# The order of TensorE's work and the place of two reciprocals in the MLP stage of a cross-conditioned transformer block

### What is the reference?

```python
h = _topk_cross_attn(_ln(x) * (1 + sc_mca) + sh_mca, context, ...)   # ends in  o @ w_co + b_co
x = x + h * g_mca
h = _ln(x) * (1 + sc_mlp) + sh_mlp
u = h @ w_m1 + b_m1
a, b = (u[..., :HID], u[..., HID:])
x = x + (jax.nn.silu(a) * b @ w_m2 + b_m2) * g_mlp
```

### What does the change do?

Two calls' places in the queues change; no instruction is added or taken away. On VectorE, the two steps of the division stand before the gated products 4 and 5 and not before 0 and 1, and the residual of batch b+1 stands after all eight gated products and not after four. On TensorE, all eight up projections come first, then the output product of batch b+1, then the down projection of batch b, then the transposes of batch b+1; before, the output product stood between up projections 3 and 4, and the transposes ahead of the down projection. Here H = 4, HC = 8, KC = 2, NT = 4.

```diff
@@ VectorE @@
                 def body(b, more):
 
-                    for j in range(H):
-                        if more and j < KC:
-                            divide_vector(dve, o, B + b + 1, j)
+                    for j in range(HC):
+                        if more and H <= j < H + KC:
+                            divide_vector(dve, o, B + b + 1, j - H)
                         glu(b, j)
                     n = J * b + NT
                     if more:
                         residual(b + 1, n, False)
                         n = n + NT
-                    for j in range(H, HC):
-                        glu(b, j)
                     dve.wait_ge(s_xb, at(2 * B + b + 1))
@@ TensorE @@
                 def body(b, more):
                     pe.wait_ge(t["hready"], at(KC * (b + 1)))
-                    for j in range(H):
+                    for j in range(HC):
                         up(b, j)
                     n = J * b + NT
                     if more:
                         output(b + 1, n, False)
                         n = n + NT
-                    for j in range(H, HC):
-                        up(b, j)
-                    if more:
-                        norm_tensor(pe, t, b + 1)
                     pe.wait_ge(s_gl, at(HC * (b + 1)))
                     for w in range(NT):
                         add_tensor(pe, a, n + w, w % 2, lambda k: uT[:, k, w * P:(w + 1) * P],
                                    lambda k: wm2[:, k, :], HC)
+                    if more:
+                        norm_tensor(pe, t, b + 1)
```

### What does the profiler show before the change?

How to read it: one execution, slowest core, us unless ns; L and a number is a source line. 1 busy time by engine, 2 the same in 40 slices (tenths; PEclk the granted TensorE clock), 3 DMA queues, 4 the chain that set the end, 5 groups by cost and what they waited for, 6 DMA issues and landing times. The chain is left out here.

```text
span 1801.0 us, 36070 instructions
## 1 busy us (share of the span) xinstructions
PE 1412.6 (78%) x10454; PEld 786.2 (44%) x10454; DVE 1288.5 (72%) x6089; ACT 1029.3 (57%) x1509; POOL 1043.7 (58%) x1002
## 2 busy tenths in 40 slices
PE   6787755887453888888888888888888888259998
PEld 3454533675321444444444444444444444125555
DVE  2444434444776999999999999999999996325542
ACT  1232220343012899999999999999999997011111
POOL 0122221113133888998989989889989888234400
PEclk8898885999665899999999999999999999669999
DMA  5666675563225122222222222222222221221200
GB/s 165 184 211 212 189 217 109 132 133 96 96 93 157 32 55 54 54 54 55 53 54 54 54 54 54 54 54 55 58 56 55 55 55 67 103 93 61 102 8 16
DMA packets 240641, 158.15 MB, mean 88 GB/s; under 512 B 145591, under 2 KB 206653, under 8 KB 239933
## 3 DMA queue, kind: packets, MB, share of 16 engines
q1 hardware_dynamic: 240446, 155.95, 32.1%
HBM read 85.38 MB, written 70.53 MB: 87 GB/s over the span
## 5 line engine op out<-in xcount | busy, mean ns | idle before, releaser
L1070 DVE MAX8 cand<-S 128x8 f32<-128x101 f32 (+1 forms) x4096 | 761.9, 248 | 12.3 <-DVEq L1130 8.4
L1186 ACT ACTIVATE W<-psB 128x512 f32<-128x512 f32 (+1 forms) x832 | 467.9, 638 | 71.7 <-PE psB L1259 70.2
L1025 POOL TENSOR_SCALAR N<-S,next 128x1601 bf16<-128x1601 f32 x256 | 411.9, 1609 | 42.7 <-DVE next L1091 22.8
L1029 POOL TENSOR_SCALAR N<-N 128x1601 bf16<-128x1601 bf16 x256 | 390.9, 1527 | 49.2 <-POOL N L1025 39.6
L1168 ACT COPY S<-psS 128x1601 f32<-128x1601 f32 x256 | 389.8, 1523 | 42.0 <-PE psS L1234 30.7
L1256 PE MATMUL psB<-Q,K 99*128 99x512 bf16 (+1 forms) x832 | 320.2, 385 | 31.6 <-POOL N L1029 25.6
L1259 PE MATMUL psB<-negbig,N 128*128 128x128 bf16 (+1 forms) x3328 | 323.0, 219 | 0.0
L1234 PE MATMUL psS<-K,Q 96*128 96x512 bf16 (+1 forms) x1024 | 223.3, 341 | 114.0 <-ACT S L1168 96.6
L1259 PEld LDWEIGHTS psB<-negbig,N 128*128 128x128 bf16 (+1 forms) x3328 | 259.7, 99 | 99.5 <-issue 1.1
L1272 PE MATMUL psO<-W,VO 128*32 128x512 f32 x1536 | 205.4, 607 | 0.7 <-ACT W L1186 0.7
L368 POOL TENSOR_TENSOR Pt<-R,Pt 128x512 bf16<-128x512 f32 (+1 forms) x56 | 58.8, 1049 | 205.6 <-DVE Pt L362 205.6
(11 more groups left out here) (121 smaller groups left out, 1905.2 us busy)
## 6 DMA issues: line engine op xcount, KB each, us to landing
K<-kc_d SPq DMA_DIRECT2D x64, 300.2 KB, 3.0
oc_d<-OL SPq DMA_DIRECT2D x256, 64.0 KB
odd<-oc_d SPq DMA_DIRECT2D x24, 512.0 KB, 4.5
kc_d<-Pt SPq DMA_DIRECT2D x24, 384.0 KB, 3.8
vc_d<-vhc SPq DMA_DIRECT2D x4, 1664.0 KB, 7.0
VO<-vc_d SPq DMA_DIRECT2D x64, 104.0 KB, 3.5
cs<-in_ctx_dram SPq DMA_DIRECT2D x4, 1536.0 KB
kc_d<-Pt SPq DMA_DIRECT2D x24, 256.0 KB, 4.1
```

The costliest lines, as they stand in the source:

```text
L1025: nc.gpsimd.tensor_scalar(N[r][w][:, 0:LC], S[r][w][:, 0:LC], -1.0, next8[r][:, w, 7:8], ALU.mult, ALU.add).then_inc(s_half, 1)
L1029: nc.gpsimd.tensor_scalar(N[r][w][:, 0:LC], N[r][w][:, 0:LC], FAR, 0.0, ALU.min, ALU.max).then_inc(s_pick, 1)
L1070: run = nc.vector.max(cand[:, w, 8 * c:8 * c + 8], S[r][w][:, c * RUN:min(LC, (c + 1) * RUN)])
L1186: nc.scalar.activation(W[0:rows[kt], slot(k, kt), :], psB[bank(k, j)][0:rows[kt], :], ACT.Exp).then_inc(s_e, 1)
```

### How long did it take before?

| | us |
|---|---|
| median of 3 executions (lowest, highest) | 1801.54 (1795.81, 1802.66) |
| profiled execution, its time | 1802.79 |
| profiled execution, span | 1801.0 |
| first up projection of the MLP stage starts at | 1576.72 |
| first up projections of the turns of batches 1, 2, 3 start at | 1649.56, 1701.09, 1752.68 |
| first pair of tiles of one up projection with nothing to wait for: from start to start of the next | 3.43 |
| output products of the first three turns: last one is over, and the next up projection starts, at | 1620.06, 1671.60, 1723.19 |

### What was predicted before the run?

A ring through GpSimd's sums set the turns; TensorE would become the limit, 0.7 us more per turn. Two such turns and a last gain of 9.0 give 7.5 us, less about 5 for the clock: 1798.5 us, range 1792 to 1805.

### Faster or slower?

The kernel now needs 0.66% less time.

The kernel became faster: 1788.91 us (1783.66 to 1790.46) against 1800.80 us (1795.81 to 1802.66), a ratio of 0.9934 with a 95% interval of 0.9910 to 0.9959, or 11.9 us. The profiled execution took 1783.66 us, with a span of 1781.9 us. Run again later, beside the kernel before on another chip, it took 1787.00 us against 1803.28 us, a ratio of 0.9916 (0.9898 to 0.9934).

The account below looks back on a forecast made before the run.

Parts of the forecast that it names:

- a ring sets the turns: MLP turns: GpSimd's sums release reciprocals, then output product, norm and GpSimd's next sums; the change leaves these links as they are.
- filling TensorE's idle 20 us in the first turn: First turn, behind the reciprocals: four more up projections fill TensorE's 20.07 us, and the output product still ends near 1620.1.
- the down projection's third product needs a PSUM buffer that VectorE frees only after the residual, the norm and GpSimd's bias addition: Down projection: buffer free at 1629.8, two products done at 1627.1, so TensorE waits about 3.3 us.
- The clock's cost: TensorE behind the 3.3 us wait: a lower granted clock in each of three turns, about 5 us lost.
- The strongest way to the other side: Open wait for hT also drops TensorE's clock: another 5 us, time near 1805; no chance of its own, slower overall 0.05.
- TensorE becomes the limit: Later turns: next reciprocal waits for gated product 3, at 1655.7 instead of 1654.97, 0.7 us more per turn.
- The price of the exposed transposes: Behind the down projection: transposes and hT, no longer hidden by it, cost TensorE 1.3 + 1.7 us.
- the prediction's own terms: Output product's end to next up projection: 14.1 + 3.3 + 3.0 = 20.4 us instead of 29.4, a last gain of 9.0.

### Why was the prediction wrong?

The main cause of the outcome: four up projections, 4 x 3.43 = 13.7 us of TensorE's work, are no longer left behind the last output product. Room for them was in the first turn, where TensorE had stood idle for 20.1 us for the reciprocals and now stands for 7.1; between two later output products there are eight up projections in either order. So the change pays once, at the end: from the last output product to the end the kernel takes 67.0 us and not 79.7. With the old order put back in the third turn alone, TensorE stood idle for 15.7 us in that turn, the time to the end was 79.5 us again, and the kernel took 1796.0 us, where the kernel before, run beside it, took 1794.1. The new place of the transposes is part of the gain: with them put back ahead of the down projection, the stage was only 2.0 to 4.6 us shorter than before, and not 11.6 to 13.8.

- **That a ring sets the turns, so that the change doesn't shorten them, was right.** Output product, norm, GpSimd's sums with their transfers, reciprocals, output product: from one to the next it took 51.4 to 51.6 us before and 51.9 to 52.2 us after. With one of the three sums left out, the reciprocals no longer waited, and the stage took 211.3 us and not 225.2 to 225.6.
- **That filling TensorE's idle 20 us in the first turn moves nothing by itself was right.** The first turn took 54.3 us in one profile of before and 56.6 us in the other, and 54.2 to 54.6 us after; of the 2.3 us between those of before, 1.5 lie ahead of the first up projection, where both orders are the same.
- **The step that failed is "the down projection's third product needs a PSUM buffer that VectorE frees only after the residual, the norm and GpSimd's bias addition".** VectorE's count waits for the bias addition of the batch at hand. GpSimd makes that one behind this batch's norm, in the turn before; the one that the trace shows behind the norm in the same turn is the next batch's. VectorE took the down projection's first result directly behind the norm and was done with it at 1619.15, 0.6 us before TensorE needed the buffer at 1619.72, and TensorE ran through the down projection at full clock. The 3.3 us of waiting were not there in any turn.
- **The clock's cost, "about 5 us" over three turns, fell with it.** It hung on that wait alone, and TensorE's granted clock stayed at 1.00 from the down projection to the second reciprocals of the second turn. With the wait put in by hand, TensorE stood idle for 3.2 to 3.5 us in each turn, the clock fell to between 0.55 and 0.77 behind two of the three, at 1.7 us each, and the stage was 7.5 to 7.9 us longer. The prices were right, for two turns of the three, and the wait was read off the wrong batch.
- **The strongest way to the other side, a drop of the clock behind the open wait for `hT`, did not come.** TensorE waited 1.8 to 1.9 us for `hT` in each turn, and the granted clock behind it was 1.00 each time.
- **That TensorE becomes the limit, "at 0.7 us more per turn", was wrong for the same reason.** Without the wait the up projections start 16.8 us behind the output product, not 20.4, and the reciprocals still stand 3 us idle for GpSimd. The turns did grow, by 0.3 to 0.8 us, but along the ring: the third sum waits 5.8 to 6.0 us for its transfer where it waited 5.3 to 5.4, while the store of the finished batch is now issued during that transfer. In the kernel with one sum left out the store is issued during the second transfer, and there the second sum waits 5.8 to 6.0 us and not 5.2 to 5.5. So the longer wait goes where the store goes; the store alone was not moved.
- **The price of the exposed transposes, 1.3 + 1.7 us, was right:** 2.9 us from their start to the next up projection. With the transposes put back ahead of the down projection the stage was 9.2 to 9.6 us longer, since TensorE then waits 5.0 us for the norm.

With the wait struck out, the prediction's own terms give 29.4 (29.5 as measured) - 14.1 - 3.0 = 12.3 us at the end and nothing per turn; 12.7 us were measured there, and 11.6 to 13.8 us over the stage.

### What carries over to other kernels?

In a loop whose turns are set by a ring through other engines, moving an engine's own work to where it had been waiting gains nothing per turn; it pays where the ring ends, in the last turn (here the turns became 0.3 to 0.8 us longer, and 12.7 us were gained at the end). So ask of each moved block what is left behind the last link. And before a wait is charged, work out from the counts which turn's event it waits for: a semaphore with the right name may have been reached a turn ago.

### What did the runs show of the hardware?

- Idle time does not fix what the clock does behind it. With the wait for the next batch's bias addition put in, holes of TensorE of the same 3.5 us, in one execution, were followed by a granted clock of 0.77 and 0.55 in one turn (1.7 us lost) and of 1.00 in the next; in the kernel with one sum left out, a wait of 1.86 us was followed by a granted clock of 0.70 over 5.7 us in one turn and of 1.00 in the next. The first output product, behind 26 us of idle time, took 6.75 and 5.31 us in two executions of the kernel before. The Trainium skill, page "TensorE: Matmul & The Clock Gate", Part 1, says that the slow stretch at the start of work varies from run to run of the same kernel; these two times agree.
- In the second turn of the kernel after, VectorE's additions of two SBUF operands (`xs<-xs,tmp`) that met an instruction of GpSimd took 0.89, 2.08 and 1.35 us, and each ended 0.3 us behind that instruction; with GpSimd at rest they took 0.42 us. The multiplication with a PSUM operand (`tmp<-psV,gate`) took 0.41 us in the same stretch. The Trainium skill, page "GPSIMD Engine Reference", section "Specifications", names contention with VectorE's instructions that have two SBUF inputs; the trace agrees. The down projection's results were taken in time all the same.
